# A graph kernel's diffusion stage: small products placed between scatter tiles, destinations turned one group later

## The diff under test

The 24 small products of a group no longer stand in one piece at the end of its step. They run in the next step, behind scatter tiles 2 to 7, so the last group needs one step more. For that the source one-hots have ROLL = 6 rooms instead of three. The destination one-hots are turned one step later than before, behind scatter tile 1 of the step that uses them, and ScalarE's copy of them stands between the source one-hots and the destination one-hots of the group after next, with one room instead of two. The lookup moves from behind tile 2 to behind tile 4. Semaphores are merged (`turn_taken`, `distance`) and two added. VectorE's code is unchanged.

```diff
-    hot = k.sb("hot", [P, 3, G, P], BF16)
+    hot = k.sb("hot", [P, ROLL, G, P], BF16)
-    dstT = k.sb("dstT", [P, 2, LOOKED, P], BF16)
+    dstT = k.sb("dstT", [P, LOOKED, P], BF16)
...
             def one_hots(turn):
                 act.wait_ge(rec_in[turn.slot], 16 * turn.used)
-                need(act, out_done, turn.g - 2)
+                need(act, out_done, turn.g - ROLL + 1)
...
             def step(turn, inside):
-                then = turn.after(2)
+                after, then = turn.after(1), turn.after(2)
                 if inside(2):
                     one_hots(then)
-
+                if inside(1):
+                    act.wait_ge(dst_turned, after.g + 1)
+                    need(act, rows_read, LOOKED * after.g)
+                    nc.scalar.activation(dstT[:, :, :], dstT_ps[:, 0:LOOKED], ACT.Copy).then_inc(dst_copied, 1)
+                if inside(2):
                     need(act, near_ready, then.g - 2)
                     dst_one_hots(then)
                     act.wait_ge(hot_turned, then.g + 1)
                     nc.scalar.activation(hotT[:, then.slot], hotT_ps[:, :, :], ACT.Copy).then_inc(hot_copied, 1)
-                    need(act, rows_read, LOOKED * (then.g - 1))
-                    nc.scalar.activation(dstT[:, then.r % 2], dstT_ps[:, 0:LOOKED], ACT.Copy).then_inc(hot_copied, 1)
...
+            BESIDE = ((), (), (0, 1), (2,), (3,), (4, 5), (6,), (7,))
+
             def step(turn, inside):
-                g, after, then = turn.g, turn.after(1), turn.after(2)
+                g, before, after, then = turn.g, turn.after(-1), turn.after(1), turn.after(2)
...
-                    if inside(1) and t == 2:
-                        pe.wait_ge(hot_copied, 2 * (g + 2))
-                        need(pe, row_chosen, (LOOKED + 1) * (g + 1) - 1)
+                    if inside(-1) and t == 1:
+                        block_of = packed_blocks(pe, packed, before.g)
+                        pe.wait_ge(parts_ready, g)
+                    if inside(1) and t == 1:
+                        pe.wait_ge(dst_hot_ready, g + 2)
+                        need(pe, dst_copied, g + 1)
                         for u in range(LOOKED):
-                            for n in range(3):
-                                last = nc.tensor.matmul(rows_ps[u][:, :, :], dstT[:, after.r % 2, u], stalk_parts[:, n], start=(n == 0), stop=(n == 2))
-                            last.then_inc(rows_read, 1)
+                            last = nc.tensor.transpose(dstT_ps[:, u], dst_hot[:, after.slot, u], c["ident"][:, :])
+                        last.then_inc(dst_turned, 1)
...
+                    if inside(1) and t == 4:
+                        pe.wait_ge(dst_copied, g + 2)
+                        need(pe, row_chosen, (LOOKED + 1) * (g + 1) - 1)
+                        for u in range(LOOKED):
+                            for n in range(3):
+                                last = nc.tensor.matmul(rows_ps[u][:, :, :], dstT[:, u], stalk_parts[:, n], start=(n == 0), stop=(n == 2))
+                            last.then_inc(rows_read, 1)
+                    if inside(-1):
+                        for u in BESIDE[t]:
+                            for n in range(3):
+                                last = nc.tensor.matmul(flow_ps[:, bass.ds(block_of[u], 1), :].rearrange("p a s -> p (a s)"), hot[:, before.r, u], parts[:, before.slot, u, n], start=False, stop=False)
+                        if t == G - 1:
+                            last.then_inc(out_done, 1)
...
                         if t == G - 1:
-                            pe.wait_ge(dst_hot_ready, g + 3)
-                            for u in range(LOOKED):
-                                last = nc.tensor.transpose(dstT_ps[:, u], dst_hot[:, then.slot, u], c["ident"][:, :])
                             last.then_inc(hot_turned, 1)
-                if inside(0):
-                    pe.wait_ge(parts_ready, g + 1)
-                    for t in range(G):
-                        for n in range(3):
-                            last = nc.tensor.matmul(flow_ps[:, bass.ds(block_of[t], 1), :].rearrange("p a s -> p (a s)"), hot[:, turn.slot, t], parts[:, turn.slot, t, n], start=False, stop=False)
-                    last.then_inc(out_done, 1)
-            walk(pe, -2, GROUPS - 1, GROUPS, step)
+            walk(pe, -2, GROUPS, GROUPS, step)
```

## The computation

```python
x_stalk = x @ W_r + b_r                      # (12500, 4)
src, dst = (edge_index[0], edge_index[1])
diff = x_stalk[dst] - x_stalk[src]
out = jnp.zeros_like(x_stalk)
out = out.at[dst].add(diff)
out = out.at[src].add(-diff)
out = out @ W_o + b_o
return jax.nn.gelu(out, approximate=False)
```

## Baseline

| | |
|---|---|
| median of 3 runs | 7583.66 us (7580.14 to 7599.16) |
| profiled execution, own time | 7603.9 us |
| its span in the profile | 7602.2 us |
| granted TensorE clock, mean | 0.878 of full speed |
| PE busy | 6568.3 us (86%) |
| DVE busy | 5973.0 us (79%) |
| ACT busy | 4320.9 us (57%) |
| POOL busy | 4488.2 us (59%) |

### One profiled run, no edit

The page is one execution under the profiler, slowest core; times in us unless marked ns, Lnnn a source line. Parts: engine busy times, 40 slices in busy tenths (PEclk is TensorE's granted clock), DMA queues, the critical chain, the costliest instruction groups (busy, mean ns, idle before and its releaser), DMA issues. The chain is left out here.

```text
span 7602.2 us, 197934 instructions
## 1 busy us (share of the span) xinstructions
PE 6568.3 (86%) x43842; PEld 4886.8 (64%) x43843; DVE 5973.0 (79%) x21927; ACT 4320.9 (57%) x12722; POOL 4488.2 (59%) x4492
## 2 busy tenths in 40 slices
PE   5777777777776999999999999997899999999995
PEld 4565555655565777777777777776455555555553
DVE  9877777777776888888888888887677777777776
ACT  0233333333335666666666566654787887787886
POOL 0477777777775656666666566650555555555550
PEclk7777777777778999999999999996899999999997
DMA  4111111111115556556556565573211111111112
GB/s 150 29 38 38 38 38 38 38 39 38 39 36 142 163 161 168 165 166 168 163 166 167 159 168 167 164 158 75 18 16 16 16 17 16 16 16 16 16 16 71
DMA packets 888193, 632.81 MB, mean 83 GB/s; under 512 B 424616, under 2 KB 803599, under 8 KB 887952
## 3 DMA queue, kind: packets, MB, share of 16 engines
q0 software_dynamic: 196480, 354.80, 19.2%
q1 hardware_dynamic: 663248, 250.07, 13.4%
q10 hardware_dynamic: 28224, 25.70, 1.0%
HBM read 539.74 MB, written 90.21 MB: 83 GB/s over the span
## 5 line engine op out<-in xcount | busy, mean ns | idle before, releaser
L804 POOL DMA_INDIRECT attend_kv<-kv_dram,attend_rec x1664 | 1719.4, 1033 | 1111.9 <-PE attend_sum_ps L1086 640.6
L595 POOL DMA_INDIRECT records_dram<-sort_rec,sort_row x1564 | 1550.9, 992 | 524.7 <-issue 469.1
L1470 POOL DMA_INDIRECT diffuse_far<-stalks_dram,diffuse_rec x1248 | 1214.3, 973 | 1092.2 <-DMA diffuse_rec<-records_dram 773.5
L1601 PE MATMUL diffuse_flow_ps<-diffuse_placed,diffuse_dst_hot 128*128 128x392 f32 x3328 | 1513.6, 569 | 12.1 <-issue 6.6
L1086 PE MATMUL attend_sum_ps<-attend_kv,attend_hot 128*128 128x272 f32 x3328 | 1116.9, 422 | 107.5 <-DVE attend_kv L936 93.4
L580 ACT ACTIVATE sort_table<-sort_table_ps 128x98 f32<-128x98 f32 x1568 | 399.1, 255 | 1322.0 <-PE sort_table_ps L539 1237.0
L1553 DVE SCALAR_TENSOR_TENSOR diffuse_placed<-all_row,diffuse_of,diffuse_differs 128x392 f32<-128x392 f32 x1664 | 1013.1, 619 | 0.3
L503 PE MATMUL sort_other_ps<-all_ident,sort_src_f 128*128 128x128 f32 x1568 | 585.6, 374 | 446.0 <-DVE sort_junk_r L459 436.0
L957 DVE TENSOR_TENSOR all_sums<-all_sums,attend_sum_ps 128x272 f32 x1664 | 717.2, 431 | 241.6 <-PE attend_sum_ps L1086 239.2
L542 PE MATMUL sort_first_ps<-sort_table,sort_hot_pT 128*128 128x98 f32 x3136 | 872.8, 369 | 0.0
L542 PEld LDWEIGHTS sort_first_ps<-sort_table,sort_hot_pT 128*128 128x128 f32 x3136 | 639.3, 252 | 115.6 <-issue 35.0
(11 more groups left out here) (233 smaller groups left out, 14846.8 us busy)
## 6 DMA issues: line engine op xcount, KB each, us to landing
attend_q<-queries_dram SPq DMA_DIRECT2D x1664, 64.0 KB
attend_kv<-kv_dram,attend_rec POOLq DMA_INDIRECT x1664
diffuse_own<-queries_dram SPq DMA_DIRECT2D x1664, 3.0 KB
records_dram<-count_blank SPq DMA_DIRECT2D x32, 806.0 KB, 17.7
attend_rec<-records_dram SPq DMA_DIRECT2D x208, 124.0 KB
diffuse_rec<-records_dram SPq DMA_DIRECT2D x208, 124.0 KB, 2.0
records_dram<-sort_rec,sort_row POOLq DMA_INDIRECT x1564
diffuse_far<-stalks_dram,diffuse_rec POOLq DMA_INDIRECT x1248
```

What stands on the lines that cost most here:

```text
L595: nc.gpsimd.indirect_dma_start(rec_dram[:, :], bass.IndirectOffsetOnAxis(ap=row[0:parts, h, j:j + 1], axis=0), rec[0:parts, h, j], None).t ...
L804: nc.gpsimd.indirect_dma_start(kv[:, turn.slot, t, 0:DH + DIM], None, kv_dram[:, :], bass.IndirectOffsetOnAxis(ap=rec[:, turn.slot, t, DST ...
L1470: nc.gpsimd.indirect_dma_start(far[:, turn.slot, t], None, stalks_dram[:, :], bass.IndirectOffsetOnAxis(ap=rec[:, turn.slot, t, DST:DST + ...
L1601: nc.tensor.matmul(flow_ps[:, :, :], dst_hot[:, turn.slot, t], placed[:, t], start=False, stop=False).then_inc(tile_into, 1)
```

## Forecast, written ahead of the run

TensorE bounds the kernel before at 10.17 us a group; afterwards a lookup loop of 10.07 us does. 0.1 us x 208 is 21 us, somewhat more with fewer VectorE pauses: 7550 us, range 7470 to 7680.

## Measured

The kernel needs nearly the same time, 0.26% more.

| | median | runs |
|---|---|---|
| before | 7599.16 us (7580.14 to 7621.89) | 17 |
| changed | 7618.73 us (7597.42 to 7632.70) | 17 |

The ratio is 1.0026, with a 95% interval of 1.0015 to 1.0036: slower by about 20 us. The forecast was 7550 us, a small gain.

The account below looks back on a forecast made before the run.

Parts of the forecast that it names:

- spread, the products should give back 1.0 us a group, 208 us: Diffusion stage, TensorE: small products between scatter tiles cost 1.07 us instead of 2.08; 208 us gained if that were all.
- The starved stretch that preceded the slow clock goes: TensorE at a group's end: the issue-bound small products, followed by a 0.50 clock for at least 2 us, disappear.
- The bound passes to a loop over the lookup: Diffusion stage: lookup to choice, next group's first placed tile, next lookup sum to 10.07 us, against 10.17 a group today.
- 0.1 us a group is gained, 21 us: Diffusion stage: the new loop is 0.1 us under today's group time, over 208 groups 21 us.
- somewhat more: VectorE's chain: gain beyond 21 us where it has fewer pauses than in the group read; no size given.
- The strongest way to a slower kernel: TensorE's waits before a group's first tiles: clock halves every second group, 0.5 us a group, about 7665 us; slower 0.33.
- ScalarE's copy of the turned destinations could delay the lookup: ScalarE: this copy, now behind a group's one-hots, could likewise make the kernel slower; no size or own chance given.

## Review

### Why the prediction was wrong, though its sum came close

The main cause of the outcome: spreading the small products freed TensorE, and the later turning and lookup bound the same groups to rings of waits that are as long as a group was before, 10.17 us. With the small products spread and the destinations turned and looked up where they were, the kernel took 7479.91 us; with the later turning and lookup and the small products in one piece it took 7774.63 us, beside 7608.29 for the kernel before: 128 us less and 166 us more. Together they took 1.0026 of the kernel before. With VectorE's choice taken behind the last placed tile of a group, so that two placed tiles leave the rings, the changed kernel took 7435.41 us.

- **TensorE bounds the kernel before, and the piece of small products runs at the speed of its issue; spread, the products should give back 1.0 us a group, 208 us.** Right in kind, too large in size. With nothing moved but the small products, a group took 9.46 us instead of 10.17, 128 us in all, because TensorE then waited 0.73 us a group for ScalarE's two copies. The Trainium skill, page "Trainium Kernel Development and Optimization", section "Performance Expectations", says that the busy time of matmuls is a bad measure of how near a kernel is to its roofline, the most that the hardware allows. The trace agrees: TensorE showed as busy 1732.88 of 1800 us before, and the same matmuls in another order gave back 7% of the period.
- **The starved stretch that preceded the slow clock goes.** Right: the granted clock is 1.00 over 1800 us, where it was 0.92. It was worth nothing in the sum, since TensorE then waited 130.9 us for placed tiles instead of 5.1.
- **The bound passes to a loop over the lookup: 0.70 us from lookup to choice, 4.87 from the choice to VectorE's first placed tile of the next group, 4.5 from that scatter tile to the next lookup, 10.07 in all.** The sum is right to 0.1 us, in part by luck. In one group the terms were 0.70, 4.88, 0.09 and 4.45, but that is the group in which VectorE took longest. In the mean of 176 they were 0.70, 4.66, 0.06 and 4.75: one term was about 0.2 us too long, the other 0.25 too short.
- **So 0.1 us a group is gained, 21 us, and "somewhat more" where VectorE's chain has fewer pauses: 7550 us.** This is the step that failed, in both halves. The 0.1 us was the difference of two times of about 10 us, the old period and the new loop's sum, and its terms came from one group; it measured 0.00 (10.17 us before and after). The sum gave 7563 us, and the last 13 us had no term at all. And the "somewhat more" took VectorE's chain for the only loop. VectorE's part did come out shorter, but the stretch from the first tile to the lookup, sized as TensorE's own work, grew by as much. Two things stand in it that the prediction put at nothing. The second tile stands behind the near products, which wait for ScalarE's copy of the turned one-hots; that copy starts only behind tile 7, and tile 7 too hangs on the lookup. Then TensorE's instruction stream reads block numbers (two loads of 0.30 us) before it turns the destinations. In a group in which VectorE's chain was 0.4 us shorter (4.49 us) the period was 10.16 us all the same. With the four operations that split the next destinations taken out of VectorE's chain, the chain was 0.30 us shorter in the mean and the kernel took 1.0011 of the kernel before, with 10.16 us a group; one loop alone would have given some 60 us (0.30 x 208, an estimate). Two loops ran through the same lookup, and the prediction timed one.
- **The strongest way to a slower kernel: the clock halves in the new waits.** It did not: the waits of 0.3 to 0.7 us at a group's last and first tiles left the clock at 1.00 throughout. **ScalarE's copy of the turned destinations could delay the lookup:** not seen as a wait in the trace; it was ScalarE's other copy, of the source one-hots, that held the near products.

Open is the last 0.26%. The two profiled executions differ by 3 us in span, and the diffusion stage, from its first scatter tile to the first turn of the final stage, by 1.8 us (7478.68 less 5358.5 us before, 7481.55 less 5359.6 after). The 20 us between the medians are thus not in the pair of traces, and no run isolates them. Open too is how the second loop divides between ScalarE's copy and the reading of the block numbers: no run moves either alone.

The Trainium skill, page "Perfetto Trace Analysis", section "Identifying the Most-Contended Engine", says to work first on the engine with the highest occupancy, and to judge TensorE by its arithmetic rate and its weight loads' busy time in place of its matmuls'. By that rule the engine is ScalarE here: busy 79% of the stretch after the change, against 75% of VectorE and 49% of TensorE's weight loads. By plain busy time it is TensorE (90%). It was the order on VectorE, with no work removed, that gave about 180 us. In this ring of waits occupancy did not name the place to act.

### What to carry to other kernels

When work moves off the engine that bounds a pipeline, add up the loops that were slack before: from a result, through each engine that must have it, back to the next such result, and all of them, not the first one found. Take the terms as means over many groups, with the waits in them, and not from one group. A product that other engines wait for belongs early in a step, and its consumer behind the work that doesn't need it. A forecast that is the difference of two sums of equal size is "no change", whatever its sign.

### What the runs showed of the hardware

The 24 small products of width 4 took 2.08 us in one piece where TensorE's weight loads stood waiting for issue between them (0.18 us at a time), and 1.07 us in a later group where they hardly did: 87 against 45 ns each. The slow clock of the kernel before (0.50 of full, 1.2 GHz, from 6214 to 6216 us) came after such a piece. Not every such piece brought it: one of 2.02 us at 6200.56 was followed by a clock of 1.00 till 6212 us. In the changed kernel TensorE is busy less (1628.57 against 1732.88 us of 1800) and stayed at 1.00: less busy time and a higher clock went together here. With the piece put back and the lookup late, the clock fell again, to 0.97 in the mean. A load of block numbers into TensorE's sequencer took 0.30 us.
